# A decoder's opening stage reordered: one pair of sequences to the attention maxima first, the other seven between them

**Trace summary.** One profiled execution on the slowest core, in us unless ns is written; L12 is line 12 of the kernel. 1 busy time (PEld: TensorE's weight loads), 2 busy tenths in 40 slices (PEclk: granted clock), 3 DMA queues, 4 the chain that ended last, 5 costly groups with the idle time before them and its releaser, 6 DMA issues.

```text
span 597.5 us, 15875 instructions
## 1 busy us (share of the span) xinstructions
PE 546.5 (91%) x6018; PEld 431.3 (72%) x6018; DVE 375.4 (63%) x761; ACT 337.1 (56%) x478; POOL 239.9 (40%) x201
## 2 busy tenths in 40 slices
PE   3888677999999999999999999999998888699996
PEld 3367444778778778777778787787786555599996
DVE  4961553666766766767667667667653677665654
ACT  1652126667667667667666666676665465535421
POOL 7492169733624525535436336246203305400000
PEclk9996557999999999999999999999997998899999
DMA  8344160073763764755745836737610030000001
GB/s 229 106 98 80 59 142 1 19 178 88 152 156 79 162 147 90 171 129 111 171 106 117 181 90 140 158 80 158 131 27 2 16 127 2 0 1 2 1 2 31
DMA packets 21790, 55.91 MB, mean 94 GB/s; under 512 B 6390, under 2 KB 14839, under 8 KB 21492
## 3 DMA queue, kind: packets, MB, share of 16 engines
q1 hardware_dynamic: 21748, 55.37, 39.7%
HBM read 18.03 MB, written 0.46 MB: 31 GB/s over the span
## 4 chain that ended last, share of the span: by engine, by line
PE 81%; DVE 7%; ACT 6%; issue 3%; POOL 1%; DMA 1%; DVEq 0%; ACTq 0%; POOLq 0%
PE st L464 25%; PE ms L464 19%; PE mx L464 18%; PE pv L464 18%; DVE part_max L1103 2%; ACT q_stack L1403 1%; POOL xn L1768 1%; DVE s_max L1189 1%; DMA x_sb<-in_x 1%; PE mx L833 1%; ACT q_f L1514 1%; DVE s_rel L1195 0%; DVE ffn L962 0%; ACT q_parts L1517 0%; DVE stats L952 0%
## 5 line engine op out<-in xcount | busy, mean ns | idle before, releaser
L1103 DVE TENSOR_REDUCE part_max<-mx 128x1 f32<-128x500 f32 x329 | 220.0, 678 | 126.0 <-PE mx L464 126.0
L1410 ACT ACTIVATE p<-st 125x896 f32<-125x896 f32 x192 | 176.0, 917 | 92.6 <-PE st L464 87.5
L464 PE MATMUL mx<-k_hi,q_blk 128*128 128x500 f32 x329 | 160.6, 499 | 3.5 <-ACT bias_b L1498 1.2
L464 PEld LDWEIGHTS st<-q_stack,k_stack 97*125 97x125 f32 x768 | 112.7, 191 | 19.1 <-issue 12.4
L464 PE MATMUL st<-q_stack,k_stack 97*125 97x224 f32 x768 | 119.8, 279 | 0.6 <-ACT q_stack L1403 0.6
L464 PE MATMUL pv<-p,v 125*32 125x112 f32 x3072 | 94.7, 263 | 1.4 <-ACT p L1410 1.4
L464 PEld LDWEIGHTS mx<-k_hi,q_blk 128*128 128x128 f32 x329 | 63.0, 196 | 33.5 <-DVE part_max L1103 26.8
L464 PEld LDWEIGHTS pv<-p,v 125*32 125x32 f32 x3072 | 70.9, 110 | 20.4 <-issue 14.4
L1702 POOL TENSOR_TENSOR k_hi<-k_f,ones 128x500 fp32r<-128x500 f32 x48 | 49.0, 1020 | 50.8 <-ACT k_f L1392 50.4
L1749 POOL TENSOR_TENSOR u_col<-u_mask 128x112 f32<-128x112 f32 x16 | 6.7, 420 | 137.5 <-DVE u_mask L1142 133.0
L1705 POOL TENSOR_TENSOR k_lo<-k_f,k_hi 128x500 fp32r<-128x500 f32 x48 | 60.3, 1257 | 3.8
(11 more groups left out here) (230 smaller groups left out, 635.6 us busy)
## 6 DMA issues: line engine op xcount, KB each, us to landing
k_stack<-k_hi SPq DMA_DIRECT2D x128, 187.5 KB, 4.6
ctx<-in_ctx_t SPq DMA_DIRECT2D x48, 250.0 KB, 2.7
k_stack<-k_lo SPq DMA_DIRECT2D x64, 187.5 KB, 4.8
w<-in_w SPq DMA_DIRECT2D x1, 2048.0 KB, 8.0
fw<-in_fw SPq DMA_DIRECT2D x1, 1029.0 KB, 11.8
xw<-in_xw SPq DMA_DIRECT2D x1, 516.0 KB, 4.6
mw<-in_mw SPq DMA_DIRECT2D x1, 450.5 KB, 4.9
x_sb<-in_x SPq DMA_DIRECT2D x1, 448.0 KB, 4.3
```

The costliest lines, as they stand in the source:

```text
L464: return pe.matmul(o, lhs, rhs, start=start, stop=stop, skip_group_check=True)
L1103: dv.tensor_reduce(part, scores, AX, ALU.max).then_inc(mx_read, 1)
L1410: ac.activation(split(p_sb[s % PB][:, :]), st[s % 2][0:CK, :, 0:HALF], ACT.Exp) \
```

**Timings so far.**

| | us |
|---|---|
| median of 3 runs | 599.81 (599.42 to 600.05) |
| profiled execution | 599.32, span 597.5 |
| PE busy | 546.5 (91%) |
| DVE busy | 375.4 (63%) |
| ACT busy | 337.1 (56%) |
| POOL busy | 239.9 (40%) |

**Task.**

```python
zxbcdt = layernorm(x) @ in_proj_w.T                    # z 256, xBC 384, dt 2
xc = silu(conv1d(xBC, conv_w) + conv_b)                # 4 taps, causal, 384 channels
state = state * exp(dt*A) + dt * x_t * B_t             # per step; 2 heads of 128, 64 states
y_t = state @ C_t + D_param * x_t
yg = y * silu(z)
yn = yg * rsqrt(mean(yg*yg) + 1e-5) * norm_w
x = x + yn @ out_proj_w.T                              # the output sum
Q = (layernorm(x) @ wq.T + bq), K = ctx @ wk.T + bk, V = ctx @ wv.T + bv
att = softmax(Q @ K.T / sqrt(8))                       # 16 heads, 56 x 1500 scores each
x = x + (att @ V) @ wo.T + bo
```

**Patch.** The D term leaves m_t and becomes a product of its own, x_s with d_ident, which accumulates in the same bank. The state products are in three parts: pair 0, pairs 1 to 3, pairs 4 to 7. The output sum of pair 0 comes right behind its own state product, and the output sums of pairs 1 to 7 come one behind each of the first seven maxima. The decay scans take a bank (two pairs, two heads) in one instruction. The convolution's taps are loaded as five rows and turned by three products; before, they were loaded transposed by four transfers. The normalisation of pairs 1 to 7 is in two pieces on GpSimd, between which the keys of sequence 1 are split. The row of ones in k_stack1 is written by a transfer instead of GpSimd.

```diff
-            for i in range(3):
-                first = (DI, 0, 128)[i]
-                sp.dma_start(tap_w[:, i, :], conv_w[:, first:first + 128].rearrange("k p -> p k"),
-                             allow_slow_non_contiguous=True).then_inc(ld_s, 16)
...
+            sp.dma_start(tap_rows[0:TAPS, :], conv_w).then_inc(ld_t, 16)
+            sp.dma_start(tap_rows[TAPS:TAPS + 1, :], rows).then_inc(ld_t, 16)
...
+            def state_output(js, c):
+                pe.wait_ge(sig["x_done"], c + 1)
+                pe.wait_ge(sig["d_ident"], MH)
+                pe.wait_ge(sig["m_half"], c + 1)
+                for j in js:
+                    for h in range(MH):
+                        o = st[1 - c][:, h, (j % HP) * PT:(j % HP + 1) * PT] if j > 0 else pv[:, h * PT:(h + 1) * PT]
+                        x_j = x_s[:, j, h * HD:(h + 1) * HD]
+                        mm(o, x_j, d_ident[:, h, :], stop=False)
+                        last = mm(o, x_j, m_t[:, j, h, :], start=False)
+                last.then_inc(sig["y_ps"], 1)
...
             project(st[1], 2 * DI, sig["in_ps"])
+            pe.wait_ge(ld_t, 32)
+            for i in range(3):
+                first = (DI, 0, 128)[i]
+                last = mm(ms[:, i * (TAPS + 1):(i + 1) * (TAPS + 1)], tap_rows[:, first:first + 128],
+                          ident[0:TAPS + 1, 0:TAPS + 1])
+            last.then_inc(sig["tap_ps"], 1)
             project(st[0], DI, sig["in_ps"])
...
+            transpose_x(0)
             value_product(b0, 0)
+            transpose_x(1)
+            pe.wait_ge(sig["z_done"], 4)
+            state_output(range(0, 1), 0)
+            state_output(range(1, HP), 0)
             value_product(b0, 1)
...
+            mamba_output(0, mx[0][0:PT, 0:D], mx[0][0:PT, 256:257])
+            state_output(range(HP, NP), 1)
             value_product(b0, 2)
...
+            pe.transpose(st[1][:, 1, 0:PT], xn2[:, 0, :], ident[0:PT, 0:PT]).then_inc(sig["u2_ps"], 1)
             key_product(b1, 0)
...
+            key_product(b1, 1)
+            key_product(b1, 2)
...
             for u in range(NU):
                 max_product(b0, u)
-                if u == REST_UNITS[0]:
-                    rest_inputs()
...
+                if u < NP - 1:
+                    rest_output(u + 1)
...
+                if u == 11:
+                    rest_input(0)
+                if u == 12:
+                    rest_query(0)
+                    rest_part(0, 0)
...
+                if u == 14:
+                    rest_part(0, 2)
+                    rest_input(1)
...
+            dv.wait_ge(sig["tap_ps"], 1)
+            dv.tensor_copy(tap_w[:, :, :], ms[:, 0:3 * (TAPS + 1)].rearrange("p (i k) -> p i k", i=3)) \
+                .then_inc(sig["tap_in"], 1)
             dv.wait_ge(sig["dt_exp"], 1)
...
-                    for k in range(4):
-                        j, h = 4 * c + 2 * n + k // 2, k % 2
-                        dv.tensor_tensor_scan(decay[:, j, h, :], st[1 - c][0:PT, n, k * PT:(k + 1) * PT],
-                                              dt_ident[:, j, h, :], 0.0, ALU.mult, ALU.add).then_inc(sig["decay"], 1)
...
+                    dv.tensor_tensor_scan(decay[:, js, :, :].rearrange("p j h t -> p (j h t)"), st[1 - c][0:PT, n, 0:HALF],
+                                          dt_ident[:, js, :, :].rearrange("p j h t -> p (j h t)"), 0.0, ALU.mult,
+                                          ALU.add).then_inc(sig["decay"], 1)
...
-            po.wait_ge(sig["m_half"], 1)
-            po.tensor_tensor(m_t[:, pairs[0], :, :], m_t[:, pairs[0], :, :],
-                             bc(d_ident[:, :, :], [PT, HP, MH, PT], 1), ALU.add).then_inc(sig["m_first"], 1)
...
+                for i, piece in enumerate(pieces):
...
+                    po.tensor_tensor(xn2[:, p, :], xn2[:, p, :], bc(rstd[:, p], shape, 2), ALU.mult) \
+                        .then_inc(sig["xn_rest"], 1)
+                    po.wait_ge(sig["xn_rest"], i + 1)
+                    split_keys(Batch(None, 1), i + 1)
```

More of the change, by code:

```diff
@@ L193, in build @@
         v_sb = [sb("v0", [CK, NC, VC], where=context), None]
-        key_mask = sb("key_mask", [CK, NC, S], I32, early)
+        sq = sb("sq", [D, MH, TOK], where=early)
+        w_outn = sb("w_outn", [128, 2, D], where=early)
         mw = sb("mw", [128, MW_N], where=early)
         w_in, w_out, norm_w, conv_b = (mw[:, a:a + n] for a, n in MW.values())
-        tap_w, tap_b = sb("tap_w", [128, 3, TAPS], where=early), sb("tap_b", [128, 2], where=early)
-        w_outn = sb("w_outn", [128, 2, D], where=early)
+        tap_rows, tap_w = sb("tap_rows", [TAPS + 1, 3 * 128], where=early), sb("tap_w", [128, 3, TAPS + 1], where=early)
         small_sb = sb("small_sb", [PT, 3, MH], where=early)
@@ L205, in build @@
         u_t = sb("u_t", [D, TOK], where=early)
+        yg = sb("yg", [D, MH, TOK], where=early)
+        key_mask = sb("key_mask", [CK, NC, S], I32, early)
         conv = [sb(f"conv{i}", [128, TOK], where=early) for i in range(3)]
@@ L332, in build @@
         half_pairs = [range(0, NP // 2), range(NP // 2, NP)]
-        pieces = [range(1, HP + 1), range(HP + 1, NP)]
+        pieces = [range(1, HP), range(HP, NP)]
         piece_tokens = [slice(p.start * PT, p.stop * PT) for p in pieces]
@@ L429, in _ @@
             sp.dma_start(key_mask[:, :, :], mask_t).then_inc(ld_k, 16)
+            sp.dma_start(row_sb[:, :], rows).then_inc(ld_r, 16)
             load_ctx(Batch(None, 1))
@@ L443, in _ @@
             load_ctx(Batch(None, 2))
-            wait(sp, sig["x1"], NP)
+            sp.wait_ge(sig["const"], 1)
+            sp.wait_ge(sig["x1"], NP)
+            sp.dma_start(k_stack[1][3 * GR:STK, :, :].bitcast(F32).rearrange("o g (a b) -> o (g a) b", b=CK),
+                         ones[0:1, 0:CK].unsqueeze(1).broadcast_to([1, NG * NC, CK])).then_inc(ones_in, 16)
             stack_keys(Batch(None, 1))
@@ L697, in transpose_x, with mamba_output @@
                 last.then_inc(sig["xc_ps"], 1)
-            project(st[1], 2 * DI, sig["in_ps"])
+            def state_output(js, c):
[9 more added lines that the diff above has]
+                last.then_inc(sig["y_ps"], 1)
+            def mamba_output(j, o, ss):
+                for h in range(MH):
+                    last = mm(o, yg[:, h, j * PT:(j + 1) * PT], w_outn[:, h, :], start=(h == 0), stop=(h == 1))
+                last.then_inc(sig["o_ps"], 1)
+                for h in range(MH):
+                    last = mm(ss, sq[:, h, j * PT:(j + 1) * PT], ones[:, 0:1], start=(h == 0), stop=(h == 1))
+                last.then_inc(sig["ss_ps"], 1)
+            project(st[1], 2 * DI, sig["in_ps"])
+            pe.wait_ge(ld_t, 32)
[4 more added lines that the diff above has]
+            last.then_inc(sig["tap_ps"], 1)
             project(st[0], DI, sig["in_ps"])
@@ L703, in _ @@
             pe.wait_ge(ld_w, 16)
+            pe.wait_ge(sig["tap_in"], 1)
             key_product(b0, 0)
@@ L708, in _ @@
             key_product(b0, 1)
+            spread_decay(1)
             project_gate(2)
-            spread_decay(1)
             project_gate(3)
@@ L741, in mamba_output @@
[L741 to L770, removed]
+            pe.wait_ge(sig["yg"], 1)
+            pe.wait_ge(sig["sq"], 1)
@@ new lines, in _ @@
+            pe.wait_ge(sig["w_outn"], 2)
+            mamba_output(0, mx[0][0:PT, 0:D], mx[0][0:PT, 256:257])
+            state_output(range(HP, NP), 1)
+            value_product(b0, 2)
+            pe.wait_ge(any_done, 1)
+            mm(mx[1][0:1, 0:1], any_masked[:, :], ones[0:CK, 0:1]).then_inc(flag_ps, 1)
+            pe.wait_ge(sig["yg"], 2)
+            pe.wait_ge(sig["xn"], NP + 1)
+            pe.transpose(st[1][:, 1, 0:PT], xn2[:, 0, :], ident[0:PT, 0:PT]).then_inc(sig["u2_ps"], 1)
@@ L794, in rest_queries, with rest_output @@
[L794 to L808, removed]
+            def rest_output(j):
+                pe.wait_ge(sig["yg"], 3)
+                pe.wait_ge(sig["sq"], 3)
+                pe.wait_ge(sig["qa"], 1)
+                o = st[0][0:PT, 1, (j - 1) * D:j * D] if j < HP else st[1][0:PT, 1, (j - HP) * D:(j - HP + 1) * D]
+                mamba_output(j, o, st[0][0:PT, 1, 384 + j:385 + j] if j < HP else st[0][0:PT, 0, j:j + 1])
@@ new lines, in output_bias, with output_bias_rows @@
+            def output_bias():
+                pe.wait_ge(ld_w, 16)
+                pe.wait_ge(sig["q_f"], NG)
+                for a in range(2):
+                    last = mm(st[1][0:1, 0, 0:D], col(bv_rows, a), wo_rows[:, a * D:(a + 1) * D], start=(a == 0),
+                              stop=(a == 1))
+                last.then_inc(sig["bias_ps"], 1)
+            def output_bias_rows():
+                pe.wait_ge(sig["bias"], 1)
+                mm(st[1][0:PT, 0, D:2 * D], ones[0:1, 0:PT], row_sb[:, DI:DI + D]).then_inc(sig["bias_row"], 1)
@@ new lines, in rest_input @@
+            def rest_input(i):
+                piece = pieces[i]
+                pe.wait_ge(sig["xn_rest"], i + 1)
```

(250 more changed lines are left out.)

79 lines of the change are left out of this document (16 added, 63 removed).

**Predicted.** One chain through the opening stage was taken to bind, up to the first score product at 97.37 us. That product 5 us earlier plus about 1 us from GpSimd gave 594 us, range 586 to 601, chance 0.75 faster.

**Effect.** The edit cost 0.69% of the run time.

The changed kernel takes 601.77 us (median of 20 runs, 599.41 to 605.19), the kernel before 599.09 us (20 runs beside them, 594.14 to 600.42). The ratio is 1.0069, 95% interval 1.0048 to 1.0090: slower by 0.7%. The profiled execution took 600.67 us, its span 598.9 us. Most runs of the kernel before lie in two groups, near 594.5 and 599.5 us, the slower ones with a lower mean granted clock (0.945 to 0.951 against 0.956 to 0.964 among the 25 runs beside the first experiments), and its profiled execution is one of the slower group.

A forecast was written before the change was run, and what follows sets the result against it.

The forecast's parts named there:

- first maximum about 57, maxima and queries about 35 us: Opening stage: first maximum at about 57 us instead of 67; maxima and queries, carrying seven outputs, about 35 instead of 30.
- a loss by a clock that falls before the state products: Strongest way to lose: half clock makes the state products' 8 us cost 16; first score near 100, kernel 602 us.
- The 35 us: Opening stage: maxima and queries together take about 35 us instead of 30, since they carry the seven outputs.
- The outputs between the maxima: Output sums of pairs 1 to 7, moved behind the first seven maxima: about half of their 11 us hidden.
- The costs against it: Opening stage: about 4 us more state matmuls at full clock, and a convolution delayed by an estimated 3 us.
- D as products: State products on TensorE: matmuls double, adding about 4 us at full clock; a GpSimd addition of 3.23 us goes away.
- The taps: Taps come from products behind the first projection; VectorE waits for them before the softplus chain, delaying the convolution 3 us.
- The scans over a bank: Decay scans in the opening stage: taking a bank at once gives back at most 2 us.
- The microsecond that I expected from a freer GpSimd: First batch: about 1 us gained from a GpSimd that is free earlier.
- First score product: forecast near 92: End of the opening stage on TensorE: first score product near 92 us instead of 97.37, 5 us earlier.

The follow-up runs named there:

- the first experiments: Begin with VectorE's wait for the small weight transfers moved behind sequence 0's maxima, against the changed kernel: 590.59 us, ratio to the kernel before 0.9892.

**Why the prediction was wrong.**

The main cause: TensorE computed the first score maximum 11.3 us earlier, at 55.67 us, but VectorE didn't read it before 63.84 us. It waited, ahead of its branch on the mask, for 34 small loads of weights and of a mask that the maxima don't need. TensorE stood 5.25 us for it, its granted clock fell from 1.00 to 0.50, and four of the seven outputs that had been put between the maxima ran at half speed. With that one wait moved behind the maxima the changed kernel took 590.59 us instead of 601.77, 1.1% below the kernel before (ratio 0.9892, 0.9818 to 0.9966).

- **The step that failed: "first maximum about 57, maxima and queries about 35 us".** I counted from TensorE's first product to the first score product. The product came as forecast (55.67 us); the stretch behind it took 43.60 us instead of 35. I had taken it that VectorE reads a maximum as soon as TensorE has made it. Before, the first read came 0.82 us behind the product's start; after, 8.17 us. A maximum has a producer and a reader, and of the reader I counted only its work and not the waits in its program, where this one stood all along. In the kernel before it cost nothing, since the last of the loads was issued 10 us ahead of the first read:

```profile
57.69 0.30 SPq L442 DMA_DIRECT2D fw<-in_fw  x1
67.82 1.26 DVE L1103 TENSOR_REDUCE part_max<-mx 128x1 f32<-128x500 f32 x2 [2.66 <-PE mx L464]
```

With the wait moved in the kernel before, the ratio was 0.9997 (0.9954 to 1.0040). The loads, 32 of them with one issue every 0.34 us, set a floor under the first read, 59.64 us, and the reordering didn't move it: the last was issued at 57.69 us before and at 57.88 us after.

- **The clock: the right danger in the wrong place.** At the first read the changed kernel was still 3.98 us ahead (63.84 against 67.82 us); it lost that and 1.90 us more on the way to the first score product, 35.43 us instead of 29.55. I had named a loss by a clock that falls before the state products, with the outputs then binding on TensorE, and priced it at 602 us. The state products ran at 1.00; the clock fell in the gap behind the third maximum, between 60 and 62.5 us (0.85 there, 0.50 after). That the price came so near the 601.77 is in part luck, since the state products lost nothing. What the clock cost is measured: with the gap filled by 5.28 us of useless products it was 30.26 us from first read to first score product instead of 35.43, and the kernel took 596.55 us. The Trainium skill, "TensorE: Matmul & The Clock Gate", section "HAM oscillation — how this bites in real kernels", tells of a wait for transfers between blocks of products that brings the clock down, so that the next block starts slow. The trace agrees, with 5.25 us of standing ahead of 0.50.

- **The 35 us were near for a reader that is ready.** With the wait moved, the stretch from the first product to the first score product took 33.40 us (56.09 to 89.49). That the slow stretch of the changed kernel took 35.43 us from its first read, close to the forecast, is chance.

- **The branch was left out.** Once the last load has landed, VectorE needs 4.2 us for the branch and its first instruction. With the wait moved, the branch begins at 53.13 us, beside the layout of the queries (53.12 to 54.95 us), and is over when TensorE's first product releases the first read at 56.91; behind the loads it lies bare. With the 750 KB of context that are loaded just then sent later, it still took 3.72 us. The Trainium skill, "Runtime: NRT & Kernel Launch", section "Instruction fetch mechanics", says that a taken branch whose target isn't at hand forces a fetch before the engine can go on. The 3.03 to 3.68 us without a named releaser agree with that, and the trace of the changed kernel has three instruction transfers, 0.02 MB in all, between the branch and the first read (60.3 to 63.84 us); but it doesn't say which engine they are for, so that VectorE waited for them isn't shown.

- **The outputs between the maxima: right.** With the wait moved, putting them ahead of the maxima instead cost 4.6 us (595.15 against 590.59).

- **The costs against it were near.** D as products: the state products of pairs 4 to 7 take 3.65 us (45.11 to 48.76) instead of 1.94, and all of them 7.2 us instead of 3.95, 3.3 us more, where I had said 4. The taps delay the convolution from 18.95 to 21.90 us, 2.95 us, where I had said 3. The scans over a bank take 4.13 us instead of 4.60, a gain of 0.5 where I had allowed 2. The microsecond that I expected from a freer GpSimd in the first sequence isn't there: 25.11 us from its scores to the next one's in both kernels. None of these decided the outcome.

In sum: 594 us was forecast and 601.77 came. First score product: forecast near 92, came at 99.27, and at 89.49 with the wait moved.

**What to carry to other kernels.**

Before pulling a stage forward, list every wait in the program of each engine that has to take part, also those that cost nothing now, with the time at which each is satisfied: the latest of them is the new start. Put a wait where its data are first used and not ahead of a branch, since behind a late wait the branch lies bare too. And price a gap on TensorE by what runs behind it: 5.25 us of standing cost another 5 us in slow products.

**What the runs showed of the hardware that I had not expected.**

- A branch on a value in memory cost VectorE 3.7 to 4.4 us from the landing of the last load that it waited for to the first instruction behind it (4.20, 4.37 and 3.72 us in three kernels).
- Useless work made the kernel faster: with 5.28 us of products that nobody reads it took 596.55 us instead of 601.77.
- Being busy didn't bring the clock back: from 65 to 70 us the changed kernel's TensorE was busy for 5.00 of 5.00 us at a granted clock of 0.50, and so it was in the next 5 us.
- With the same order on TensorE, the seven outputs ahead of the maxima, the granted clock had fallen to 0.62 in the window from 57.5 to 60 us in one profiled execution and was 1.00 in that of another kernel, which differed only in a wait of VectorE; the cause is open.
